# Masking the later keys of a causal attention on VectorE after the exponential, in place of TensorE before it

## The diff under test

The mask matmuls after the scores and the bfloat16 table `causal_kq` go. A float table `kept_kq` is added to the constants, 3.0e38 where the query may see the key and 0 where it may not. After each half pass's exponential, VectorE replaces the 128 columns of the diagonal block (4 heads, 128 x 512 floats) with their minimum with the table, in place, and the values of a pass wait for its second minimum. VectorE's order in the first sequence becomes: reduction 2s, the two minima of pass s, reduction 2s + 1. The looks keep their own mask. Loops that are empty with two sequences are dropped.

```diff
--- before.py
+++ after.py
@@ -718,6 +718,7 @@
     dve_o = Steps(k, "heads_out", ["raw", "out"], BATCH + 1)
     moved = Once(k, "reciprocals_moved", range(BATCH))
     pool_s = Steps(k, "by_slot", ["vm"], BATCH)
+    cut = Steps(k, "later_keys_cut", [f"c{s}{h}" for s in range(4) for h in range(2)], BATCH) if causal else None
     k.arena.used = k.arena_kept
 
     vm = [k.arena.take(8 * 128).rearrange("p (c j f) -> p c j f", c=2, j=4) for _ in range(2)]
@@ -795,17 +796,16 @@
                         last = pe.matmul(place(sbank, g, e)[:, first:SEQ],
                                          k.cb["ident"][own, row:row + 1].to_broadcast([64, 128]),
                                          shift[jj][own, first:SEQ], start=False, stop=True, skip_group_check=True)
-                if causal:
-                    for e in range(2):
-                        last = pe.matmul(sbank[:, 2 * h + e, :, c * 128:(c + 1) * 128], k.cb["ident"],
-                                         twice(k.cb["causal_kq"]), start=False, stop=True, skip_group_check=True)
                 last.then_inc(pe_s.sem, 1)
 
             def values(i, par, s):
                 c, jj = rounds[s]
                 first = 128 if causal and c else 0
 
-                pe.wait_ge(act_s.sem, act_s.at(i, f"e{s}1"))
+                if causal:
+                    pe.wait_ge(cut.sem, cut.at(i, f"c{s}1"))
+                else:
+                    pe.wait_ge(act_s.sem, act_s.at(i, f"e{s}1"))
                 if s == 0:
                     pe.wait_ge(pool_s.sem, pool_s.at(i, "vm"))
                     pe.wait_ge(dve_o.sem, dve_o.at(i, "raw"))
@@ -925,8 +925,17 @@
 
         @block.vector
         def _(dve):
-            for s in (dve_m, dve_o):
+            for s in (dve_m, dve_o, cut) if causal else (dve_m, dve_o):
                 s.prime(dve)
+
+            def cut_later_keys(i, s):
+                c = rounds[s][0]
+                for h in range(2):
+                    dve.wait_ge(act_s.sem, act_s.at(i, f"e{s}{h}"))
+                    own = half(prob[s % 2], h)[:, :, :, c * 128:(c + 1) * 128].rearrange("p g j t -> p (g j) t")
+                    kept = k.c["kept_kq"].unsqueeze(1).to_broadcast([128, 4, 128])
+                    dve.tensor_tensor(own, own, kept, ALU.min).then_inc(cut.sem, 1)
+
             def reduce(b, n):
                 dve.wait_ge(pe_m.sem, pe_m.at(b, f"m{n}"))
 
@@ -965,17 +974,24 @@
             if beside is not None:
                 for step in range(5, 8):
                     beside.row_step(dve, step)
-            for n in range(8):
-                reduce(1, n)
-            for i in range(1, BATCH - 1):
-                trip(i, True)
-            trip(BATCH - 1, False)
+            if causal:
+                for s in range(4):
+                    reduce(1, 2 * s)
+                    cut_later_keys(0, s)
+                    reduce(1, 2 * s + 1)
+                heads_raw(0)
+                for s in range(4):
+                    cut_later_keys(1, s)
+                heads_out(0)
+            else:
+                for n in range(8):
+                    reduce(1, n)
+                trip(BATCH - 1, False)
             trip(BATCH, False)
 
         @block.gpsimd
         def _(pool):
             pool_s.prime(pool)
-
             for par in range(2):
                 last = pool.memset(vm[par], 0.0)
             last.then_inc(slots_cleared.sem, 1)
@@ -998,9 +1014,6 @@
 
             for par in range(2):
                 trip(par, par)
-            for ii in range(1, BATCH // 2):
-                for par in range(2):
-                    trip(ii * 2 + par, par)
             if beside is not None:
                 beside.spread(pool, range(8))
 
@@ -3561,6 +3574,7 @@
         "sum_to_head": np.eye(128, k=-HEAD_DIM, dtype=f),
         "sum_row": (feature[:, None] % 16 >= 8).astype(f),
         "head_row": (feature[:, None] % 16 < 8).astype(f),
+        "kept_kq": np.where(feature[:, None] > feature[None, :], 0, 3.0e38).astype(f),
     }
 
     inv = (1.0 / 10000.0 ** (np.arange(0, 8, 2, dtype=f) / f(8))).astype(f)
@@ -3571,7 +3585,7 @@
     c["rot_pairs"], c["cos_pairs"], c["sin_pairs"] = rotation(8, True), np.cos(pairs), np.sin(pairs)
     token = np.arange(128)
     later = token[None, :] > token[:, None]
-    b = {"ident": eye, "ones": np.ones((128, 128), f), "causal_qk": np.where(later, NEG, 0), "causal_kq": np.where(later.T, NEG, 0)}
+    b = {"ident": eye, "ones": np.ones((128, 128), f), "causal_qk": np.where(later, NEG, 0)}
     b = {name: bf16_pairs(a) for name, a in b.items()}
     return c, b
```

## The program it belongs to

```python
x = rng_normal(16, 256, 128)          # 16 sequences of 256 tokens, 128 features
# causal attention, 16 heads, 8 features in each head
q, k, v = heads(h @ Wq), heads(h @ Wk), heads(h @ Wv)       # 16 x 16 x 256 x 8
scores = einsum('bhid,bhjd->bhij', q, k) * 8 ** -0.5
scores = where(j > i, -inf, scores)                          # later keys are not seen
out = softmax(scores, axis=-1) @ v
x = x + merge(out) @ Wo
```

## Baseline

| | |
|---|---|
| time, median of 3 runs | 895.28 us (894.52 to 896.5) |
| profiled execution | 896.38 us |
| its span on the slowest core | 894.6 us |
| spans of the 8 cores | 888.4 to 894.6 us |
| busy on the slowest core | PE 782.4, PEld 548.6, DVE 537.6, ACT 521.4, POOL 301.7 us |
| window 446 to 480 us, the first causal attention | PE 29.89, DVE 10.89, ACT 16.31, POOL 4.06 us busy in 34 us |
| window 648 to 682 us, the second | PE 31.09, DVE 13.14, ACT 17.03, POOL 4.06 us busy in 34 us |
| granted TensorE clock in both windows | 1.00 |

### Its profile

The page is one execution under the profiler, slowest core; times in us unless marked ns, Lnnn a source line. Parts: engine busy times, 40 slices in busy tenths (PEclk is TensorE's granted clock), DMA queues, the critical chain, the costliest instruction groups (busy, mean ns, idle before and its releaser), DMA issues. The chain is left out here.

```text
span 894.6 us, 16460 instructions; the slowest of 8 cores (888.4 to 894.6 us)
## 1 busy us (share of the span) xinstructions
PE 782.4 (87%) x6471; PEld 548.6 (61%) x6471; DVE 537.6 (60%) x853; ACT 521.4 (58%) x962; POOL 301.7 (34%) x223
## 2 busy tenths in 40 slices
PE   7678788888889899899898899899889998787997
PEld 5454556666666477477645467467645887455876
DVE  2784699999944855854633765764742425543524
ACT  5456588888835766765454775774534831234831
POOL 0259788888820740640010650660110000000000
PEclk9699899999999999999999999999999999979999
DMA  8162000110021200300000300300500300000300
GB/s 264 42 180 100 13 24 29 37 39 28 7 86 55 68 1 22 75 2 0 2 2 12 83 2 7 89 1 7 188 2 1 96 1 1 0 1 2 96 1 13
DMA packets 20525, 37.52 MB, mean 42 GB/s; under 512 B 3936, under 2 KB 15840, under 8 KB 19808
## 3 DMA queue, kind: packets, MB, share of 16 engines
q1 hardware_dynamic: 20448, 36.46, 13.9%
HBM read 25.37 MB, written 1.61 MB: 30 GB/s over the span
## 5 line engine op out<-in xcount | busy, mean ns | idle before, releaser
L3248 DVE TENSOR_TENSOR_SCAN arena<-banks,arena 128x1024 f32<-128x1024 f32 x64 | 140.8, 2265 | 3.3 <-ACT banks L3159 3.2
L3273 POOL TENSOR_TENSOR arena<-arena 128x1024 f32<-128x1024 f32 x56 | 130.6, 2360 | 21.3 <-ACT arena L3165 21.1
L1908 POOL TENSOR_TENSOR arena<-arena 128x512 f32<-128x512 f32 x32 | 51.4, 1605 | 88.7 <-DMA arena<-arena 88.7
L3159 ACT ACTIVATE banks<-banks 128x1020 f32<-128x1020 f32 x64 | 64.7, 1010 | 23.9 <-PE banks L3019 23.3
L131 PE MATMUL banks<-w_constants_norm 128*128 128x256 bf16 x473 | 65.8, 281 | 8.7 <-PEq L2806 5.3
L556 DVE TENSOR_REDUCE arena<-banks 128x4 f32<-128x1024 f32 (+1 forms) x48 | 49.8, 1046 | 33.4 <-PE banks L543 27.8
L1277 ACT ACTIVATE arena<-banks,arena 128x256 f32<-128x256 f32 x128 | 55.8, 473 | 21.7 <-PE banks L1236 21.7
L3165 ACT COPY arena<-banks 128x512 f32<-128x512 f32 x112 | 60.8, 598 | 6.1 <-PE banks L3043 5.8
L131 PEld LDWEIGHTS banks<-w_constants_norm 128*128 128x128 bf16 x473 | 46.6, 100 | 26.2 <-issue 14.1
L1246 PE MATMUL banks<-arena 128*128 128x256 f32 x256 | 61.3, 396 | 0.0
L3019 PE MATMUL banks<-arena 128*128 128x255 bf16 x256 | 41.2, 286 | 22.0 <-DVE arena L3248 19.2
(11 more groups left out here) (354 smaller groups left out, 1660.3 us busy)
## 6 DMA issues: line engine op xcount, KB each, us to landing
arena<-arena SPq DMA_DIRECT2D x48, 128.0 KB, 2.3
arena<-in_l_ffn SPq DMA_DIRECT2D x1, 4197.0 KB, 15.9
arena<-scratch_g SPq DMA_DIRECT2D x16, 256.0 KB, 5.2
w_l_ffn<-in_l_ffn SPq DMA_DIRECT2D x1, 3864.5 KB, 18.9
arena<-in_term_picks SPq DMA_DIRECT2D x2, 1536.0 KB, 11.8
arena<-arena SPq DMA_DIRECT2D x32, 64.0 KB, 2.0
w_ssm_scan<-in_ssm_scan SPq DMA_DIRECT2D x1, 1545.5 KB, 18.2
arena<-scratch_d SPq DMA_DIRECT2D x64, 16.0 KB, 1.7
```

The source lines that it names most:

```text
L1908: pool.tensor_tensor(half[b][:, g, :], half[b][:, g, :], sin_w, ALU.mult).then_inc(sides[b].sem, 1)
L3159: act.activation(bank, bank, ACT.Exp).then_inc(decayed.sem, 1)
L3248: dve.tensor_tensor_scan(own(n), line(decay_bank[n % 2]), own(n), 0.0, ALU.mult, ALU.add)\
L3273: pool.tensor_tensor(four(h[par][:, m * 1024:m * 1024 + 1024]), four(buffer_of(t, n)), Bs[par].unsqueeze(1).to_broadcast([128, 4, SEQ]), A ...
```

## Forecast, written ahead of the run

The prediction took VectorE's chain of reductions and minima to bound the first sequence. Head start 0.65 us plus 0.1 us gave 0.7 us per stage, 1.4 us for both, less 0.3 us for constants: 894.2 us, range 892.0 to 896.6.

## Measured

The kernel needs nearly the same time, 0.40% less.

The changed kernel takes 892.21 us, the kernel before 895.85 us on the same chip: a ratio of 0.9960, 95% interval 0.9950 to 0.9971. It is 3.6 us faster. The profiled execution took 892.16 us. Disturbed executions are left out of the ratio.

A forecast was written before the change was run, and what follows sets the result against it.

The forecast's parts named there:

- within 0.2%: Whole kernel: the outcome that its time stays within 0.2% of the kernel before; chance 0.50.
- the side that was given 0.33: Whole kernel: the outcome that it becomes faster by over 0.2%; chance 0.33.
- VectorE takes over as the limit in the first sequence: Causal attentions, first sequence: VectorE's reductions and minima set the pace, two passes taking 7.7 us against 7.66 before.
- The minima at 0.68 us each: Causal attentions: 16 added VectorE minima of 128x512 floats per stage, at least 0.68 us each by the nearest form.
- The feared 1.15 us: Counter-case for the minima: 1.15 us each, eight in the chain adding 3.7 us per stage, kernel about 901.5 us.
- The head start of 0.65 us: Causal attentions, before the first look: two half passes each 0.32 us shorter without masks, 0.65 us in all.
- The second sequence gives 0.1 us more: Causal attentions, second sequence: ScalarE nearly always busy, minima fill VectorE's idle time; a gain of 0.1 us per stage.
- 0.3 us for the longer constants: Kernel start: the longer constants cost about 0.3 us, taken off the gain of both stages.

## Review

### Why the prediction held its range and missed the size

The prediction was 894.2 us, a gain of 1.1 us over 895.3, with "within 0.2%" as the likeliest outcome. Measured were 892.2 us, a gain of 3.6 us or 0.4%. The time lay inside the range (892.0 to 896.6), near its lower end, and the side that was given 0.33 came. That it lay inside is luck: no step of the prediction leads to more than 1.4 us of gain, and what it names of the attentions is worth 1.2 us in the traces.

**The main cause, which the prediction did not have, is TensorE's clock in a stage that the change does not touch.** Between the two causal attentions, in the second stage that the kernel calls l0_ffn, the clock fell twice from 2.4 to 1.2 GHz for some 3.4 us in all 8 cores of the kernel before, each time after a wait of TensorE, and in no core of the changed kernel. That stretch went from 141.45 to 139.52 us: 1.9 of the 3.6 us. What removed the drops is that the stage begins some 0.6 us earlier, counted from an earlier drop near 367 us that both kernels have. With the changed kernel delayed by 0.86 us in each attention both drops came back in all cores, and it took 895.3 us, where the delay alone accounts for 1.7 of the 3.1 us. With the change in the first attention alone, ahead of that stage, the kernel took 892.4 us. In that run two cores in step, whose waits ended at 502.99 and 502.86 us, took 141.82 us with the drops and 139.44 us without. Over the 45 cores of six kernels that have the drop near 367 us, the clock fell behind the first wait where that wait ended 134.12 us or more after it, and stayed up where it ended 133.99 us or less after it. The length of the wait is not the cause: in the kernel before with fewer and wider filling matmuls, which moved an instruction fetch away from that stage's transfers, it was 1.62 us as in the changed kernel, and the clock fell on all 8 cores all the same. The Trainium skill, page "TensorE: Matmul & The Clock Gate", section "What's actually happening", says that the watch on TensorE's activity runs freely and isn't reset when a kernel starts, so that the moment of the clock's transition varies with where the first work falls; that these drops came and went with a shift of 0.13 us agrees with it.

**That VectorE takes over as the limit in the first sequence: right.** Two passes were forecast at 7.7 us from four reductions, four minima and two turnarounds (the gaps in which TensorE makes the next products for the reductions), and took 7.62 (before 7.66). Without the minima they took 6.86 us, and a stage 2.5 us less; the forecast made before that run was 6.9 us and 2.0. So 10.2 us of mask matmuls brought 1.2: without them each stage is 3.1 us shorter, as the looks and their reductions still follow one another, and the minima put 2.5 us back.

**The minima at 0.68 us each: right**, 0.684 measured. The feared 1.15 us (the median of that form in a stage where GpSimd works beside it), which would have made 901.5 us, did not come.

**The head start of 0.65 us: too small.** The first reduction came at 449.61 and not at 450.45 us, 0.84 us earlier, with the attention's first transposition in the same place to 0.03 us. A mask pair was priced at the 0.32 us between its start and the next, but the second half pass lost 0.43 us: another 0.11 us went with it, which I put down to the change between 64-row and 128-row matmuls (argued, not tried).

**The second sequence gives 0.1 us more: wrong in sign.** Ahead of it the lead was 0.9 us (the next sequence's scores at 462.47 and not 463.40 us), at the heads' output it was 0.55 (473.71 and not 474.26). Here is the timeline of TensorE in the changed kernel:

```profile
467.17 1.07 PE L815 MATMUL banks<-arena 128*32 128x256 f32 x16 [1.46 <-DVE arena L937]
...
471.55 1.07 PE L815 MATMUL banks<-arena 128*32 128x256 f32 x16 [0.33 <-DVE arena L937]
472.55 1.13 PE L828 MATMUL banks<-arena,w_constants 128*128 128x512 f32 x2
```

The values of pass 0 wait 1.46 us for a minimum that stands behind VectorE's copy of the other sequence's heads, and TensorE, which works in order, begins the next scores only behind them. So the two errors nearly cancel, and 0.6 us per stage against a forecast 0.7 is partly luck.

**0.3 us for the longer constants: not settled.** The early stages, up to the end of the first l0_ffn, vary by several us between the cores of one run. Their end was 1.4 us later, as the median of the cores, in the profiled execution of the changed kernel, while the timed runs leave no room for such a loss: 0.6, 1.9 and 0.6 us, and 0.4 us in the stages between 689 and 818 us, make 3.5 of the 3.6 us. The cause of that last 0.4 us was not tried.

### What to carry to other kernels

Matmuls taken off a busy TensorE are worth what the next chain leaves: price that chain, here reductions and turnarounds that share one pair of banks with new work on VectorE, before counting the matmuls. In a kernel in which TensorE waits as long as here (1.6 us), compare the granted clock per stage of the two traces before explaining a difference: a shift of some tenths of a microsecond can bring or remove drops in a later stage that are worth more than the change. Such a gain belongs to the moment, not to the change, and a later edit may take it back: without the minima the same stage began another 2.5 us earlier, and the drops were there again on seven of the cores. A run that delays the changed kernel by what it gained tells the two apart.

### What was not expected of the hardware

- Two cores of one run, in step to 0.13 us, parted by 2.4 us in the next 140 us: one met both drops to 1.2 GHz, the other none. In one drop four float matmuls of 512 columns took 3.28 us in place of 1.88.
- A fetch of 16 KB of instructions among transfers delays them: before, the transfer issued at 491.49 us landed at 494.77, the one issued 0.63 us ahead of it at 493.31, and a later wait of TensorE became 2.1 to 2.3 us long in place of 1.6. The fetch began 4.7 us after the first of the transfers on all 8 cores of the kernel before, and 15.6 to 21.2 us after it in the changed one. Some 30 matmuls more or fewer in an earlier stage moved it into and out of that burst. The Trainium skill, page "Runtime: NRT & Kernel Launch", section "Instruction fetch mechanics", says that instructions are refilled in blocks of 16 KiB over the sequencer's own DMA queue, and that the cost of crossing such a boundary is mostly hidden. The size agrees with the trace. Here the fetch was not hidden from the transfers, and yet cost the kernel nothing that can be seen: 141.45 us for the stretch with it and 141.61 us without.
- A pair of 128x128 mask matmuls between matmuls of 64 rows cost 0.43 us of TensorE's time where its own share of the timeline was 0.32.
